# Shifts split between GpSimd and VectorE, the running maximum in PSUM, and five of twelve weighted sums as three rounded products

## The edit

- The running maximum of a half lies in PSUM (max_ps) and not in SBUF; the first tile's scaled scores are written a second time, into it. k has three PSUM banks in place of four, and its two products of a step are squared one after the other.
- The shifts are made two tiles at a time. Those of the first six tiles of a half are VectorE's, with the maximum read from PSUM, and those of the last six are GpSimd's.
- Exponentials are made two tiles at a time, and sums of the denominator too (den2), with one fold at the end of a half; the sums are all on GpSimd.
- The weighted sums of tiles 3, 5, 7, 9 and 11 of each half are three products of rounded operands; ScalarE makes the high parts (p_hi as a second exponential, nat_hi), GpSimd the low parts. The product with ones is two products of the rounded high and low part of the denominator, but for the last batch.
- The low parts of the context and of the probabilities lie where their inputs lay, so that the context comes in six parts, each loaded once the scores that used its place are done. The weighted sum runs 20 steps behind the scores in place of 18.

The core of the diff:

```diff
-DEN_LAG = EXP_LAG + 1
-PV_LAG = EXP_LAG + 3
-TD = 6
-NPR = 6
+DEN_LAG = EXP_LAG + 2
+FOLD_LAG = DEN_LAG + 1
+ADDS = KT // 2
+PV_LAG = EXP_LAG + 5
+LOW_LAG = EXP_LAG + 3
+NAT_SPLITS = (8, 12)
+TD = 8
+TD_LAST = 8
+NPR = 8
...
 def closes(ph, j):
 
-    return j % KT == TD and (ph.b is None or 2 <= 2 * ph.b + j // KT <= 2 * B + 1)
+    return j % KT == (TD_LAST if ph.b == B and j >= KT else TD) and (
+        ph.b is None or 2 <= 2 * ph.b + j // KT <= 2 * B + 1)
+
+
+def splits_den(ph, j):
+
+    return j >= 0 and ph.b != B and j % KT == TD - 2 and closes(ph, j + 2)
...
-def vector_shifts(ph, y):
-
-    return ph.b is not None and (ph.b == B - 1 and y % 4 != 3 or ph.b == B)
-
-
-def vector_adds(ph, y):
-
-    return ph.b is not None and ph.b == B and (y % 2 == 1 or y + DEN_LAG < 3)
+def lagged_pair(ph, j, lag):
+
+    y = lagged(ph, j, lag)
+    return y if y is not None and y % 2 == 0 else None
+
+
+def adds_done(ph, y):
+
+    half, k = y // KT, y % KT // 2
+    return ph.at(2 * ADDS, ADDS * half + max(k, 1))
...
+def vector_shifts(y):
+
+    return y % KT < KT // 2
+
+
+SPLIT_PAIRS = KT // 2 - 1
+
+
+def pairs_split(ph, y):
+
+    return ph.at(2 * SPLIT_PAIRS, SPLIT_PAIRS * (y // KT) + y % KT // 2)
+
+
+ODD_PARTS = ((1, 3), (3, 6))
...
-        k_ps = ctx.enter_context(nc.psum_tensor("xa_k_ps", [P, 2, 2, 512], F32))
+        k_ps = ctx.enter_context(nc.psum_tensor("xa_k_ps", [P, 3, 512], F32))
+        max_ps = ctx.enter_context(nc.psum_tensor("xa_max_ps", [P, 512], F32))
...
+                    if splits_den(ph, j - 1):
+                        pool.wait_ge(den_hi_ready, ph.at(2, h - 1))
+                        pool.tensor_tensor(den_lo[:, :], den[:, :], den_hi[:, :].bitcast(F32), ALU.subtract
+                                           ).then_inc(den_lo_ready, 1)
...
-                    y = lagged(ph, j, SHIFT_LAG)
-                    if y is not None and not vector_shifts(ph, y):
-                        if y % KT == 0:
+                    y = lagged_pair(ph, j, SHIFT_LAG)
+                    if y is not None and not vector_shifts(y):
+                        if y % KT == KT // 2:
                             pool.wait_ge(gmax_ready, ph.at(2, y // KT + 1))
-                        if ph.b == B - 1:
-                            pool.wait_ge(shift_done, ph.at(STEPS, y))
-                        pool.tensor_tensor(score_slot(y), score_slot(y), gmax[:, (y // KT) % 2, :],
-                                           ALU.subtract).then_inc(shift_done, 1)
-                    y = lagged(ph, j, DEN_LAG)
-                    if y is not None and y % KT and not vector_adds(ph, y):
-                        add_den(pool, ph, y)
+                        pool.wait_ge(shift_done, ph.at(STEPS, y))
+                        pool.tensor_tensor(score_pair(y), score_pair(y), gmax_pair(y), ALU.subtract
+                                           ).then_inc(shift_done, 2)
+                    y = lagged_pair(ph, j, DEN_LAG)
+                    if y is not None and y % KT:
+                        wait(pool, exp_done, ph.at(STEPS, y + 2))
+                        if y % KT == 2:
+                            wait(pool, den_done, ph.at(2 * ADDS, ADDS * (y // KT)))
+                            so_far = probs_pair(y - 2)
+                        else:
+                            wait(pool, den_done, ph.at(2 * ADDS, ADDS * (y // KT) + y % KT // 2 - 1))
+                            so_far = den2[:, :, :]
+                        pool.tensor_tensor(den2[:, :, :], probs_pair(y), so_far, ALU.add).then_inc(den_done, 1)
+                    y = lagged_pair(ph, j, FOLD_LAG)
+                    if y is not None and y % KT == KT - 2:
+                        before = Phase(ph.b, ph.pair, ph.i) if h else ph.shift(-1)
+                        if before.b is None or 2 * before.b + 1 - h >= 2:
+                            wait(pool, s_done, pos_d(before, 1 - h) + 1)
+                        wait(pool, den_done, ph.at(2 * ADDS, ADDS * (y // KT + 1) - 1))
+                        pool.tensor_tensor(den[:, :], den2[:, 0, :], den2[:, 1, :], ALU.add).then_inc(den_done, 1)
+                    y = lagged_pair(ph, j, LOW_LAG)
+                    if y is not None and y % KT:
+                        pool.wait_ge(p_hi_ready, pairs_split(ph, y))
+                        pool.wait_ge(den_done, adds_done(ph, y))
+                        pool.tensor_tensor(probs_r[0:KP, (y + 1) % NPR, :], probs[0:KP, (y + 1) % NPR, :],
+                                           p_hi[:, y // 2 % (NPR // 2), :].bitcast(F32), ALU.subtract
+                                           ).then_inc(p_lo_ready, 1)
+                    if j - 1 in NAT_SPLITS and ph.within(0, 15):
+                        part = NAT_SPLITS.index(j - 1)
+                        pool.wait_ge(nat_hi_ready, ph.at(2, part + 1))
+                        pool.tensor_tensor(odd_tiles(nat_r, ph, part), odd_tiles(ctx_nat, ph, part),
+                                           odd_hi(ph, part).bitcast(F32), ALU.subtract).then_inc(nat_lo_ready, 1)
...
-                        k_cols = k_ps[0:KP, j % 2, :, :].rearrange("p k n -> p (k n)")
-                        for g in range(vector_heads(ph), UH):
-                            head = UH * (j % 2) + g
-                            own = k_cols[:, g * XD:(g + 1) * XD]
-                            act.activation(own, own, ACT.Square,
-                                           accum_out=ss[:, j // 2, head:head + 1])
-                        act.activation(squares(ph, j), k_cols[:, 0:vector_heads(ph) * XD], ACT.Square
+                        act.activation(squares(ph, j)[:, 0:4 * XD], k_ps[0:KP, (2 * j) % 3, :], ACT.Square
                                        ).then_inc(squared, 1)
                     if t == MAX_SPREAD and ended_half(ph, h):
...
-                        wait(act, shift_done, ph.at(STEPS, y + 1))
-                        wait(act, pv_done, ph.at(STEPS, y - NPR + 1))
-                        wait(act, den_done, ph.at(STEPS, y - NPR + 1))
-                        act.activation(probs[0:KP, y % NPR, :], score_slot(y), ACT.Exp).then_inc(exp_done, 1)
+                        wait(act, shift_done, ph.at(STEPS, y + 2))
+                        wait(act, pv_done, ph.at(STEPS, y - NPR + 2))
+                        if ph.b is None or STEPS * ph.b + y >= NPR:
+                            wait(act, den_done, adds_done(ph, y - NPR))
+                        act.activation(probs_pair(y), score_pair(y), ACT.Exp).then_inc(exp_done, 2)
+                        if y % KT:
+                            act.activation(p_hi[:, y // 2 % (NPR // 2), :], score_slot(y + 1), ACT.Exp
+                                           ).then_inc(p_hi_ready, 1)
+                    if j in NAT_SPLITS and ph.within(0, 15):
+                        part = NAT_SPLITS.index(j)
+                        act.wait_ge(nat_loaded[ph.parity()], nat_loads(ph))
+                        act.activation(odd_hi(ph, part), odd_tiles(ctx_nat, ph, part), ACT.Copy).then_inc(nat_hi_ready, 1)
+                    if ph.within(-1, 14):
+                        own = vector_heads(ph) - 4
+                        act.wait_ge(k_done, ph.at(2 * STEPS, 2 * STEPS + 2 * j + 2))
+                        for g in range(own, 4):
+                            head = UH * (j % 2) + 4 + g
+                            cols = k_ps[0:KP, (2 * j + 1) % 3, g * XD:(g + 1) * XD]
+                            act.activation(cols, cols, ACT.Square, accum_out=ss[:, j // 2, head:head + 1])
+                        act.activation(squares(ph, j)[:, 4 * XD:(4 + own) * XD],
+                                       k_ps[0:KP, (2 * j + 1) % 3, 0:own * XD], ACT.Square).then_inc(squared, 1)
+                    if splits_den(ph, j):
+                        act.wait_ge(den_done, ph.at(2 * ADDS, ADDS * (h - 1)))
+                        act.activation(den_hi[:, :], den[:, :], ACT.Copy).then_inc(den_hi_ready, 1)
...
+                        raw = s_ps[0:KP, bank_s(ph, j), 0:UW].rearrange("p (g q) -> p g q", q=T)
+                        key_scale = rk[:, ph.parity(), t, UH * h:UH * h + UH].unsqueeze(2).broadcast_to([KP, UH, T])
+                        if t == 0:
+                            wait(dve, max_done, ph.at(2 * (KT - 1), (KT - 1) * h))
+                            dve.tensor_tensor(max_ps[0:KP, 0:UW].rearrange("p (g q) -> p g q", q=T), raw, key_scale,
+                                              ALU.mult)
                         wait(dve, exp_done, ph.at(STEPS, j - STEPS + 1))
-                        dve.tensor_tensor(scores[0:KP, j, :, :],
-                                          s_ps[0:KP, bank_s(ph, j), 0:UW].rearrange("p (g q) -> p g q", q=T),
-                                          rk[:, ph.parity(), t, UH * h:UH * h + UH].unsqueeze(2)
-                                          .broadcast_to([KP, UH, T]), ALU.mult).then_inc(s_taken, 1)
```

(134 more changed lines are left out.)

38 lines of the change are left out of this document (18 added, 20 removed).

## The program it belongs to

```python
q = rmsnorm((x @ Wq).reshape(B, 56, 16, 128), gq)
k = rmsnorm((ctx @ Wk).reshape(B, 1500, 16, 128), gk)
v = (ctx @ Wv).reshape(B, 1500, 16, 128)
attn = softmax(einsum('bqhd,bkhd->bhqk', q, k) / sqrt(128))
out = einsum('bhqk,bkhd->bqhd', attn, v).reshape(B, 56, 2048) @ Wo
```

## The kernel as it stood

| what | before |
|---|---|
| median of 3 runs | 1398.48 us (1396.57 to 1406.26) |
| profiled execution, its own time | 1401.91 us |
| its span in the trace | 1399.7 us |
| TensorE matmul busy | 1351.7 us (97%) |
| VectorE busy | 1200.1 us (86%) |
| ScalarE busy | 919.9 us (66%), squares' accumulator reads of 188 ns among its 2742 instructions |
| GpSimd busy | 1130.9 us (81%) |
| one exponential of a tile, 448 columns, ScalarE (L1092) | 573 ns |
| one shift of a tile on GpSimd (L1032), mean | 1300 ns |
| mean granted TensorE clock | 0.987 |

### Profiler output for the unedited kernel

How to read it: one execution, slowest core, us unless ns; L and a number is a source line. 1 busy time by engine, 2 the same in 40 slices (tenths; PEclk the granted TensorE clock), 3 DMA queues, 4 the chain that set the end, 5 groups by cost and what they waited for, 6 DMA issues and landing times. The chain is left out here.

```text
span 1399.7 us, 23265 instructions
## 1 busy us (share of the span) xinstructions
PE 1351.7 (97%) x6206; PEld 1008.7 (72%) x6206; DVE 1200.1 (86%) x1655; ACT 919.9 (66%) x2742; POOL 1130.9 (81%) x1110
## 2 busy tenths in 40 slices
PE   8789899989999999999999999999999999999978
PEld 4667578767777777777777777777777777767668
DVE  4866589899899899989989999889989999997675
ACT  2567677757777777777777777777777777742342
POOL 3743214979999999999999999999999999985240
PEclk9999999999999999999999999999999999999979
DMA  7040010001010100000010101010101000020200
GB/s 240 32 161 1 24 45 23 0 11 35 9 38 14 33 16 29 20 26 23 22 26 20 28 17 30 16 32 13 33 12 36 9 22 1 23 91 1 62 1 27
DMA packets 17919, 45.47 MB, mean 32 GB/s; under 512 B 1600, under 2 KB 11968, under 8 KB 17040
## 3 DMA queue, kind: packets, MB, share of 16 engines
q1 hardware_dynamic: 17088, 44.24, 9.7%
q10 hardware_dynamic: 720, 0.10, 0.0%
HBM read 40.41 MB, written 3.93 MB: 32 GB/s over the span
## 5 line engine op out<-in xcount | busy, mean ns | idle before, releaser
L1032 POOL TENSOR_TENSOR xa_scores<-xa_scores,xa_gmax 125x448 f32<-125x448 f32 x352 | 456.5, 1300 | 14.2 <-DVE xa_scores L1171 13.9
L1202 PE MATMUL xa_k_ps<-wk_parts,xa_ctxT_hi 128*125 128x512 f32 x768 | 436.7, 569 | 4.8 <-DVE wk_parts L1195 4.8
L943 POOL TENSOR_TENSOR xa_den<-probs,xa_den 125x448 f32<-125x448 f32 x311 | 409.9, 1318 | 30.2 <-ACT probs L1092 16.7
L1269 PE MATMUL xa_o_ps<-probs,xa_ctx_nat 125*128 125x448 f32 x768 | 352.1, 539 | 0.0
L1156 DVE TENSOR_TENSOR xa_cmax<-xa_scores,xa_cmax 125x448 f32<-125x448 f32 x320 | 346.5, 1083 | 0.7
L1145 DVE TENSOR_REDUCE xa_ss<-xa_sq 125x6 f32<-125x768 f32 x360 | 337.9, 939 | 0.0
L1071 ACT ACTIVATE xa_k_ps<-xa_k_ps 125x128 f32<-125x128 f32 x720 | 190.1, 264 | 193.7 <-PE xa_k_ps L1204 138.5
L1204 PE MATMUL xa_k_ps<-wk_parts,xa_ctxT_lo 128*125 128x512 f32 x768 | 304.1, 396 | 0.0
L1203 PE MATMUL xa_k_ps<-wk_parts,xa_ctxT_hi 128*125 128x512 f32 x768 | 303.7, 396 | 0.0
L1073 ACT ACTIVATE xa_sq<-xa_k_ps 125x768 f32<-125x768 f32 x360 | 287.6, 799 | 0.0
L1130 DVE TENSOR_TENSOR xa_scores<-xa_s_ps,xa_rk 125x448 f32<-125x448 f32 x384 | 236.4, 616 | 56.5 <-PE xa_s_ps L1204 48.0
(11 more groups left out here) (166 smaller groups left out, 1644.2 us busy)
## 6 DMA issues: line engine op xcount, KB each, us to landing
ctxT_in<-in_ctxT SPq DMA_DIRECT2D x16, 750.0 KB, 10.8
xa_ctx_nat<-in_ctx SPq DMA_DIRECT2D x16, 750.0 KB
qo<-in_xq_w SPq DMA_DIRECT2D x1, 2048.0 KB, 11.0
qo<-in_xo_w SPq DMA_DIRECT2D x1, 2048.0 KB, 19.0
vo_scratch<-qo SPq DMA_DIRECT2D x2, 1024.0 KB, 4.9
vo<-vo_scratch SPq DMA_DIRECT2D x1, 2048.0 KB, 8.0
xq_wkT<-in_xk_wT SPq DMA_DIRECT2D x4, 256.0 KB, 4.3
probs<-in_xk_w SPq DMA_DIRECT2D x1, 1024.0 KB, 8.7
```

The lines of the kernel that those rows point to most:

```text
L943: eng.tensor_tensor(den[:, hy, :], probs[0:KP, y % NPR, :], den[:, hy, :], ALU.add).then_inc(den_done, 1)
L1032: pool.tensor_tensor(score_slot(y), score_slot(y), gmax[:, (y // KT) % 2, :], ALU.subtract).then_inc(shift_done, 1)
L1202: pe.matmul(out, l_hi, r_hi, start=True, stop=False)
L1269: pe.matmul(o_ps[:, hy, 0:UW], ctx_nat[:, of.parity(), ty, :], probs[0:KP, y % NPR, :], start=(ty == 0), stop=(ty == KT - 1)).then_inc(pv_ ...
```

## Measured

The edit saved 2.5% of the run time.

| | before | after |
|---|---|---|
| median | 1397.53 us (1395.48 to 1406.26, 4 runs) | 1364.31 us (1361.38 to 1365.66, 4 runs) |
| span of the profiled execution | 1399.7 us | 1363.8 us |

The ratio is 0.9753, with a 95% interval of 0.9713 to 0.9794: the kernel is 33.2 us faster by the medians. 1364.31 us lies in the range of 1362 to 1394 us, near its lower end, 10 us under the 1374 us that were given as likeliest.

A forecast was written before the change was run, and what follows sets the result against it. The prediction took TensorE to bound the batches, with GpSimd almost as full. About 32 us saved on TensorE, less some 4 us for stalls and 3 us for a longer last batch, gave 1374 us, between 1362 and 1394 us.

The forecast's parts named there:

- The cost of a product, 0.13 to 0.14 and 0.35 us saved: On TensorE, rounded products save 0.7 us a half in five weighted sums and 0.35 us in the product with ones.
- GpSimd stays under TensorE: In the batches, GpSimd's work stays about the same but needs some 31 us a half, under TensorE's 33.6 us.
- a fight over SBUF: VectorE's maximum takes 1.09 us with both inputs in SBUF, 0.61 us reading PSUM; the difference was laid to contention with GpSimd.
- The allowance for stalls, 4 us: Engines with little slack under TensorE's 33.6 us a half would stall, so some 4 us were taken off the gain.
- The longer last batch, 3 us: In the last batch the sums lie on GpSimd alone and run later, which takes 3 us off the gain.
- The saving on TensorE: In the batches, rounded products shorten TensorE by 1.05 us a half, over some 31 halves about 32 us.

## Review

### Why the prediction was right

**The main cause.** Between 400 and 1200 us TensorE has no gap before and none after, so its own work sets the time of the batches, and the change shortens it by 1.06 us a half, from 34.74 to 33.68 us. With the five weighted sums and the product with ones alone put back to float32, and the rest of the change left in place, a half took 34.74 us again and the kernel 1394.21 us, a ratio of 0.9987 to the kernel before: the rounded products are the gain. By the ratios the weighted sums are 21 us of it (1382.95 us with those alone put back) and the product with ones 11 us.

**The cost of a product, 0.13 to 0.14 and 0.35 us saved: right.** A float32 product of 448 columns costs 0.75 us of TensorE's time from start to start, three rounded ones 0.62 us, two 0.41 us. The prediction had 0.70 us a half for the weighted sums and 0.35 us for the product with ones; taken back one after the other, they measured 0.70 and 0.35 us. The Trainium skill, FP8 and Floating Point Precision, TensorE Precision Notes, says that a true float32 product is four passes through the array. If a rounded product is one pass, three and two of them would be 0.56 and 0.38 us out of 0.75 us, an estimate by that page; the trace has 0.62 and 0.41 us, so the order is as the page would have it and the measured saving is smaller.

**GpSimd stays under TensorE: right, and shown to be needed.** The prediction took GpSimd's work, counted in operations of one tile, as unchanged, and its time as falling to 31 us a half once VectorE no longer stood in its way. It fell from 34.3 to 29.9 us. The mean shift and sum of one tile before took 1.31 and 1.32 us against 1.15 us undisturbed; over the 23 of a half and the smaller ones that makes 4 us. Eight two-tile operations a half save another 1.5 us (2.13 us against twice 1.16 us), which the prediction had not counted, and the added work takes about 1 us back. VectorE and ScalarE, for which it had 31 us each, came to 29.3 and 28.5 us. The maximum on VectorE, whose inputs were both in SBUF, went from 1.09 to 0.62 us with one of them in PSUM. With the running maximum put back into SBUF and all else as changed, the kernel took 1487.14 us, 6.5% more than before the change, so that without this move the change as a whole would have been a loss. With the shifts all on GpSimd and the maximum in PSUM it took 1453.76 us. The relief gives next to no time itself; without it the gain of the rounded products is more than lost.

**How the two engines fight.** The prediction only took the difference between 1.09 and 0.61 us for a fight over SBUF. That it is a wait for the end of the other's operation, not a share of bandwidth, was shown in two ways. In the kernel with the maximum in SBUF, a maximum begun 0.24 us into a 2.11 us operation of GpSimd lasted 2.35 us, and all 165 running maxima that began during an operation of GpSimd between 400 and 1200 us ended 0.48 to 0.49 us after it. And with GpSimd's two-tile operations cut in two the mean maximum fell from 1.35 to 1.13 us and the kernel from 1487 to 1442 us, though GpSimd had more to do. The Trainium skill, SBUF — State Buffer, Who interferes with whom, says that a VectorE instruction with two SBUF inputs contends with a GpSimd instruction that reads SBUF, and that one with at most one SBUF input outside the two-port modes doesn't. The traces agree, with 1.09 us against 0.62 us for the same maximum.

**The allowance for stalls, 4 us: wrong in sign.** The prediction looked for stalls that fuller engines would bring, and added 4 us to the time. The step that failed is to have taken the kernel before as free of them, from a stage table of 400 to 1200 us. Outside of that stretch TensorE had waited 7.2 us in the profiled execution: 4.7 us at 283 us, where a single maximum on VectorE took 8.13 us beside seven operations of GpSimd in a row, and 2.5 us in three pauses near the last batch. After, 2.0 us are left up to the last tile's scores and 1.3 us come in the last batch, so the pauses fell by some 4 us where they were to grow by 4 us. That is one execution of each, and the one before was 4.4 us slower than its median. How much of it the medians hold is open. What they do show is the worth of all of the change but the rounded products: 0.13% less time than before, about 2 us, with an interval from 0.02 to 0.24%.

**The longer last batch, 3 us: right in kind.** From the last tile's scores to the closing product it grew by 1.7 us, and 1.3 us are now a wait of TensorE for GpSimd's low part there. The first scores also start 1.6 us later, which had not been counted.

**The 10 us to the likeliest value.** The prediction added 7 us for stalls and the last batch. With the rounded products taken back, the rest of the change gave about 2 us instead; that is 9 us of the 10. The last 1 us is the kernel before itself, whose median was 1398.48 us for the prediction and 1397.53 us beside the changed kernel. The saving on TensorE, the term that carries the forecast, was about 32 us as predicted.

### What to carry to other kernels

- When two engines are both at 99% or more, ask which of them, made cheaper alone, moves the time: here 111 us of slack in 800 on GpSimd, with the products left in float32, bought 0.13% of the time, and 1 us a half on TensorE bought 32 us, but only with room made first on GpSimd and VectorE.
- The maximum on VectorE that lasted nearly twice as long as its twin with an input in PSUM (1.09 against 0.62 us) was waiting for GpSimd. Moving one input to PSUM ended it; long operations on GpSimd made it worse (1.35 us); and where both engines had slack it could be left alone (1366.51 us with VectorE's shifts reading the maximum from SBUF).
- Look for pauses of the limiting engine over the whole run and not only in a stretch of steady state.

### What the runs showed of the hardware that was not expected

- A VectorE operation with both inputs in SBUF nearly always got in after the one operation of GpSimd that it met: between 400 and 1200 us all 213 maxima of the kernel before that began with more than 0.05 us of it left ended 0.48 to 0.53 us after it. But once, at 279 us, the only one of 352 above 1.7 us, a maximum of 0.61 us took 8.13 us beside seven operations of GpSimd that all kept their own length, and ended when GpSimd ran out of work. No run shows why it happened there.
- Making GpSimd's operations longer is not free for VectorE: with its inputs in SBUF both times, the maximum took 1.35 us in the mean where GpSimd's operations went up to 2.1 us, and 1.13 us where they took 1.15 to 1.3 us. For GpSimd alone a two-tile operation (2.13 us) saves 0.2 us over two of one tile (1.16 us each).
- The small operation on VectorE that adds a constant to 96 columns (L1164 before) took 1.11 us in the mean, and 0.25 us after, with its added constant read from PSUM as a second operand. No run changed this alone.
